# An attention and expert block: the output projection as three short-format products with split operands, behind the projected head

**Profile.** How to read it: one execution, slowest core, us unless ns; L and a number is a source line. 1 busy time by engine, 2 the same in 40 slices (tenths; PEclk the granted TensorE clock), 3 DMA queues, 4 the chain that set the end, 5 groups by cost and what they waited for, 6 DMA issues and landing times.

```text
span 821.0 us, 12348 instructions
## 1 busy us (share of the span) xinstructions
PE 758.6 (92%) x3882; PEld 622.2 (76%) x3882; DVE 538.8 (66%) x1692; ACT 458.0 (56%) x1148; POOL 429.0 (52%) x337
## 2 busy tenths in 40 slices
PE   4819999999999999989999999999989989998997
PEld 2517788888788888878888887888876767776674
DVE  3328877668878787887877778787765115453264
ACT  4517777767787667678757777786544212221110
POOL 0414445546345557854636884554732706656384
PEclk9959999999999999999999999999997999999999
DMA  8960840000000501100040100221349549997761
GB/s 302 282 120 1 280 152 1 1 1 1 2 1 0 180 19 42 37 22 1 1 154 23 44 34 7 71 90 65 115 119 282 129 127 253 294 281 136 185 206 52
DMA packets 61808, 84.47 MB, mean 103 GB/s; under 512 B 5768, under 2 KB 49685, under 8 KB 61744
## 3 DMA queue, kind: packets, MB, share of 16 engines
q1 hardware_dynamic: 52912, 74.04, 29.5%
q0 software_dynamic: 7680, 8.95, 5.6%
q10 hardware_dynamic: 1152, 0.69, 0.3%
HBM read 54.88 MB, written 33.51 MB: 108 GB/s over the span
## 4 chain that ended last, share of the span: by engine, by line
PE 67%; DVE 13%; ACT 8%; DMA 5%; issue 4%; SPq 3%; ACTq 0%; DVEq 0%
PE PJ L1258 18%; PE OUT L1356 10%; PE U L1345 5%; PE U L1311 5%; PE U L1502 4%; PE U L1334 4%; DMA xin<-in_dram 4%; PE U L1447 3%; PE OUT L1447 3%; PE U L1258 3%; PE U L1310 3%; PE U L1346 3%; ACT U L530 2%; DVE prob L926 2%; DMA xe<-slot_rows 2%
## 5 line engine op out<-in xcount | busy, mean ns | idle before, releaser
L719 POOL TENSOR_TENSOR qsw<-qsw,sinT 128x512 f32<-128x512 f32 x96 | 124.8, 1300 | 222.8 <-ACT qsw L517 222.2
L530 ACT ACTIVATE U<-U,nmax 128x128 f32<-128x128 f32 (+1 forms) x256 | 99.2, 388 | 103.1 <-DVE nmax L916 103.0
L916 DVE CUSTOM_DVE_ANT_0 U<-U,mask 128x128 f32<-128x128 f32 (+1 forms) x256 | 86.7, 380 | 70.6 <-PE U L1311 69.9
L1356 PE MATMUL OUT<-wo,oT 128*128 128x256 f32 x512 | 131.5, 380 | 0.0
L1258 PE MATMUL PJ<-hT_hi,w_hi 128*128 128x512 f32 x256 | 112.8, 441 | 0.8 <-issue 0.8
L1258 PE MATMUL PJ<-hT_hi,w_lo 128*128 128x512 f32 x256 | 101.7, 397 | 0.0
L1258 PE MATMUL PJ<-hT_lo,w_hi 128*128 128x512 f32 x256 | 101.7, 397 | 0.0
L1345 PE MATMUL U<-pT,vN 128*128 128x256 f32 x256 | 78.2, 387 | 23.0 <-ACT pT L538 22.4
L926 DVE TENSOR_SCALAR prob<-U,rinv 128x128 f32<-128x128 f32 (+1 forms) x256 | 95.0, 413 | 4.5
L723 POOL TENSOR_TENSOR qr<-qr,qsw 128x512 f32<-128x512 f32 x64 | 82.4, 1288 | 26.0 <-DVE qr L904 22.7
L1356 PEld LDWEIGHTS OUT<-wo,oT 128*128 128x128 f32 x512 | 87.6, 191 | 6.6
(11 more groups left out here) (201 smaller groups left out, 1607.8 us busy)
## 6 DMA issues: line engine op xcount, KB each, us to landing
wgu<-in_dram SPq DMA_DIRECT2D x32, 352.0 KB, 9.3
expert_sum<-blank SPq DMA_DIRECT2D x3, 2176.0 KB, 17.3
wd<-in_dram SPq DMA_DIRECT2D x16, 352.0 KB
slot_rows<-blank SPq DMA_DIRECT2D x1, 4624.0 KB, 30.1
xe<-slot_rows SPq DMA_DIRECT2D x16, 289.0 KB, 6.5
late_sums<-expert_sum SPq DMA_DIRECT2D x9, 512.0 KB, 9.6
wraw<-in_dram SPq DMA_DIRECT2D x8, 512.0 KB, 13.5
bcm<-mod_rows SPq DMA_DIRECT2D x8, 512.0 KB, 6.9
```

What stands on the lines that cost most here:

```text
L530: last = act.activation(U[n % 3][:, a:z], U[n % 3][:, a:z], ACT.Exp, scale=-1.0, bias=nmax[:, n % 4, j:j + 1], accum_out=rsum[:, n % 4, j: ...
L719: pool.tensor_tensor(pair3(qsw[:, n % NQSW, :]), pair3(qsw[:, n % NQSW, :]), both(sinT[:, :]), ALU.mult).then_inc(t2_done, 1)
L916: last = dve.tensor_tensor_reduce(out=U[n % 3][:, a:z], in0=U[n % 3][:, a:z], in1=mask[:, a:z], scale=-float(HD) ** -0.5, scalar=3.4e38, o ...
L1356: last = pe.matmul(OUT[b][:, t * H:(t + 1) * H], oT[:, n % NOT, t * PN:(t + 1) * PN], wo[:, head, :], start=(head == 0 and t == 0), stop=( ...
```

**Starting point.**

| what | value |
|---|---|
| median of three runs | 824.34 us (823.82 to 826.87) |
| the profiled execution: its own time | 823.17 us |
| the profiled execution: span of the trace | 821.0 us |
| TensorE matmuls, busy | 758.6 us (92% of the span), 3882 instructions |
| TensorE weight loads, busy | 622.2 us (76%), 3882 instructions |
| VectorE, busy | 538.8 us (66%) |
| ScalarE, busy | 458.0 us (56%) |
| GpSimd, busy | 429.0 us (52%) |
| chain that ended last, TensorE's share | 67% of the span |
| output projection, matmuls | 512 instructions, 131.5 us busy, 380 ns each |
| mean granted TensorE clock | 0.979 of full speed |

**Task.**

```python
# x: 8 sequences x 256 tokens x 256 features, float32
h = layernorm(x) * (1 + ca) + sa                 # ca, sa, ga, ...: modulation rows, one set per sequence
qkv = h @ W_pack                                 # 256 -> 16 heads q, 8 heads k, 8 heads v, each 128 wide
q, k = rope(q), rope(k)
k, v = causal_conv2(k, conv_k), causal_conv2(v, conv_v)
scores = q @ k.T / sqrt(128)                     # two q heads share one k and v head; window of 128 keys
out = softmax(mask(scores)) @ v                  # (tokens, 16 * 128)
x = x + ga * (out @ W_o)                         # W_o: 16 heads x 128 -> 256: the output projection
h = layernorm(x) * (1 + cb) + sb
x = x + gb * moe(h)                              # 32 experts, top 4, and a shared expert
```

**Change tried.** The output projection of a unit was two float32 products of 128x256 (four matmul instructions in the trace). It becomes six products in the short format float32r: high head output with high weights, high with low, low with high, for each of two token tiles. ScalarE rounds the head output to its high half and VectorE subtracts to get the low half, where VectorE made one copy before. The output weights are split the same way, in four parts of four heads, at steps 1, 9, 15 and 21 of the first pair (high half on ScalarE, low half on VectorE one step later); the splits of the last five parts of the projection weights move from steps 0, 2, 4, 6, 8 to 0, 3, 5, 7, 13. On TensorE the output projection moves from behind the weighted values to the end of the step, behind the projected head. The ring of head outputs has two buffers instead of four. Declarations of semaphores are left out below.

```diff
@@ -43,7 +43,9 @@
 NSUM = 3
 ROW = H + E + 1
 TOKEN = H + E
-NQSW, NOT = 3, 4
+NQSW, NOT = 3, 2
+WO_PARTS = 4
+WO_HEADS = NH // WO_PARTS
 
 
 def adaln_block(nc, x, w_pack, w_o, conv_k, conv_v, w_norm, w_router, w_gate, w_up, w_down, sw_gate, sw_up,
@@ -108,8 +110,13 @@
         rows8.close()
         prob = sb("prob", [PN, 2, 3 * PN], F32, att)
         pT = sb("pT", [PN, 2, 3 * PN], F32, att)
-        oT = sb("oT", [PN, NOT, S], F32, att)
-        wo = sb("wo", [PN, NH, H], F32, att)
+        oT_hi = sb("oT_hi", [PN, NOT, S], F32R, att)
+        oT_lo = sb("oT_lo", [PN, NOT, S], F32R, att)
+        wo_hi = sb("wo_hi", [PN, NH, H], F32R, att)
+        wo_stack = ExitStack()
+        wo = sb("wo", [PN, NH, H], F32, wo_stack)
+        wo_stack.close()
+        wo_lo = sb("wo_lo", [PN, NH, H], F32R, att)
         xin = sb("xin", [PN, TT, H], F32, att)
         nmax = sb("nmax", [PN, 4, 2], F32, att)
         rsum = sb("rsum", [PN, 4, 2], F32, att)
@@ -316,6 +323,9 @@
             p, l = divmod(n, UNITS)
             return p + 1, l
 
+
+        W_STEPS = (0, 3, 5, 7, 13)
+        WO_STEPS = (1, 9, 15, 21)
         STEPS = range(-LEAD, NU + 3)
         block = ctx.enter_context(nc.Block())
 
@@ -536,6 +546,15 @@
                 if n >= 2:
                     act.wait_ge(pv_ps, n - 1)
                 act.activation(pT[:, n % 2, :], U[n % 3][:, 0:3 * PN], ACT.Copy).then_inc(pt_done, 1)
+
+            def head_high(n):
+                act.wait_ge(pv_ps, n + 1)
+                act.activation(oT_hi[:, n % NOT, :], U[n % 3][:, 0:S], ACT.Copy).then_inc(ot_hi_done, 1)
+
+            def wo_high(k):
+                heads = slice(k * WO_HEADS, (k + 1) * WO_HEADS)
+                act.wait_ge(ld_wo, 16)
+                act.activation(wo_hi[:, heads, :], wo[:, heads, :], ACT.Copy).then_inc(wo_hi_done, 1)
 
             def v_rows(G):
                 act.wait_ge(vt_ps, G + 1)
@@ -631,14 +650,18 @@
                     v_rows(n // 4)
                 if 0 <= n + 3 < NU:
                     project(n + 3)
+                if 0 <= n - 2 < NU:
+                    head_high(n - 2)
                 if 0 <= n < NU:
                     exps_of(n)
                 if 0 <= n - 1 < NU:
                     transposed(n - 1)
                 if n % 4 == 2 and n + 2 < NU:
                     k_tap((n + 2) // 4)
-                if 0 <= n < 10 and n % 2 == 0:
-                    w_high(W_FIRST + n // 2)
+                if n in W_STEPS:
+                    w_high(W_FIRST + W_STEPS.index(n))
+                if n in WO_STEPS:
+                    wo_high(WO_STEPS.index(n))
                 if n == 11:
                     act.wait_ge(ld_wr, 32)
                     act.activation(wr_hi[:, :, :], wr[:, :, :], ACT.Copy).then_inc(wr_hi_done, 1)
@@ -927,8 +950,15 @@
                 last.then_inc(norm_done, 1)
 
             def head_out(n):
-                dve.wait_ge(pv_ps, n + 1)
-                dve.tensor_copy(oT[:, n % NOT, :], U[n % 3][:, 0:S]).then_inc(ot_done, 1)
+                dve.wait_ge(ot_hi_done, n + 1)
+                dve.tensor_tensor(oT_lo[:, n % NOT, :], U[n % 3][:, 0:S], oT_hi[:, n % NOT, :].bitcast(F32),
+                                  ALU.subtract).then_inc(ot_done, 1)
+
+            def wo_low(k):
+                heads = slice(k * WO_HEADS, (k + 1) * WO_HEADS)
+                dve.wait_ge(wo_hi_done, k + 1)
+                dve.tensor_tensor(wo_lo[:, heads, :], wo[:, heads, :], wo_hi[:, heads, :].bitcast(F32),
+                                  ALU.subtract).then_inc(wo_lo_done, 1)
 
             def w_low(n):
 
@@ -1050,8 +1080,10 @@
                 dve.tensor_tensor(carry[:, 0, :], carry[:, TT - 1, :], chosen[:, TT - 1, :], ALU.add).then_inc(carried, 1)
 
             def first_pair(n):
-                if n % 2 == 1 and n < 10:
-                    w_low(W_FIRST + n // 2)
+                if n - 1 in W_STEPS:
+                    w_low(W_FIRST + W_STEPS.index(n - 1))
+                if n - 1 in WO_STEPS:
+                    wo_low(WO_STEPS.index(n - 1))
                 if n == 2:
                     dve.wait_ge(rows_done, 1)
                     bounded_gate(0)
@@ -1352,9 +1384,14 @@
                 if l < 2 and p > 0:
                     pe.wait_ge(yg_done, 2 * (p - 1) + (b + 1))
 
+                if p == 0:
+                    pe.wait_ge(wo_lo_done, head // WO_HEADS + 1)
                 for t in range(2):
-                    last = pe.matmul(OUT[b][:, t * H:(t + 1) * H], oT[:, n % NOT, t * PN:(t + 1) * PN], wo[:, head, :],
-                                     start=(head == 0 and t == 0), stop=(head == NH - 1), skip_group_check=True)
+                    tile = slice(t * PN, (t + 1) * PN)
+                    for i, (o, w) in enumerate(((oT_hi, wo_hi), (oT_hi, wo_lo), (oT_lo, wo_hi))):
+                        last = pe.matmul(OUT[b][:, t * H:(t + 1) * H], o[:, n % NOT, tile], w[:, head, :],
+                                         start=(head == 0 and t == 0 and i == 0), stop=(head == NH - 1 and i == 2),
+                                         skip_group_check=True)
                 if head == NH - 1:
                     last.then_inc(y_ps, 1)
 
@@ -1451,7 +1488,6 @@
             for n in STEPS:
                 if n == 3:
                     pe.wait_ge(rows_done, 1)
-                    pe.wait_ge(ld_wo, 16)
                 if n == UNITS:
                     pe.wait_ge(wr_lo_done, 1)
                     pe.wait_ge(fills, 6)
@@ -1461,8 +1497,6 @@
                     scores(n)
                 if 0 <= n - 2 < NU:
                     weighted_v(n - 2)
-                if 0 <= n - 3 < NU:
-                    output(n - 3)
                 if 0 <= n - 1 < NU:
                     p_transpose(n - 1)
                 if 0 <= n < NU:
@@ -1471,6 +1505,8 @@
                         v_transpose(n // 4)
                 if n + LEAD < NU:
                     project(n + LEAD)
+                if 0 <= n - 3 < NU:
+                    output(n - 3)
                 if n == NU - 2:
                     pe.wait_ge(pj_dve, NU)
                     pe.wait_ge(sw_lo_done, SW_PARTS)
```

More of the change, by code:

```diff
@@ L231, in adaln_block @@
             sem(n) for n in ("silu_done", "sct_ps", "sct_done", "mod_ps", "rows_done", "mod_done", "modt_ps", "modt_done"))
-        w_hi_done, w_lo_done, wr_hi_done, wr_lo_done, fills = (
-            sem(n) for n in ("w_hi_done", "w_lo_done", "wr_hi_done", "wr_lo_done", "fills"))
+        w_hi_done, w_lo_done, wo_hi_done, wo_lo_done, wr_hi_done, wr_lo_done, fills = (
+            sem(n) for n in ("w_hi_done", "w_lo_done", "wo_hi_done", "wo_lo_done", "wr_hi_done", "wr_lo_done", "fills"))
         dve_own, act_own, pool_own = sem("dve_own"), sem("act_own"), sem("pool_own")
@@ L240, in adaln_block @@
             sem(n) for n in ("pj_ps", "pj_act", "pj_dve", "t2_done", "rope_done", "k0_done", "kc_done", "vt_ps", "vn_done"))
-        sc_ps, sneg_done, exp_done, rinv_done, norm_done, pt_ps, pt_done, pv_ps, ot_done = (
-            sem(n) for n in ("sc_ps", "sneg_done", "exp_done", "rinv_done", "norm_done", "pt_ps", "pt_done", "pv_ps", "ot_done"))
+        sc_ps, sneg_done, exp_done, rinv_done, norm_done, pt_ps, pt_done, pv_ps, ot_hi_done, ot_done = (
+            sem(n) for n in ("sc_ps", "sneg_done", "exp_done", "rinv_done", "norm_done", "pt_ps", "pt_done", "pv_ps", "ot_hi_done", "ot_done"))
         y_ps, yg_done, x1_done, var2, std2_done, h2_done, rms_done, xn_done, base_done = (
```

**Forecast.** The prediction took TensorE to set the pace in the attention stage: about 20 us saved there, less 6 us for new work on ScalarE and VectorE, net 14 us, giving 810 us, range 799 to 822.

**After the run.** New time over old: 1.0047, so close to no change.

The changed kernel takes 829.89 us (median of 42 runs, 821.86 to 839.96), the kernel before on the same chips 824.59 us (42 runs). The ratio is 1.0047, with a 95% interval of 1.0029 to 1.0064: the change makes the kernel slower by about 4 us. The ratio compares only the executions in the faster of two states that the chip shows (32 and 41 of the 42; their medians are 828.4 and 824.6 us). I had forecast 810.

The account below looks back on a forecast made before the run.

Parts of the forecast that it names:

- the 20 us that I counted for TensorE: Output projection in the attention stage: 0.16 us less TensorE time per unit, over 128 units, saves about 20 us.
- The size of the saving for one unit: Output projection of one unit: six short-format instructions at 0.12 us, 0.71 us, replace four taking 0.87; 0.16 us less.
- multiply it by all 128 units: Attention stage: the step saves what TensorE saves while other engines keep up, so 128 units give about 20 us.
- The 6 us for the new work elsewhere: Attention stage: 6 us given back for VectorE holding TensorE up more and for four weight splits in the first pair.
- the strongest way to the other side: Hand-over PSUM, ScalarE, VectorE delays VectorE 0.2 us in each of 128 units: 26 us against 20, ending near 830.
- The weight splits: First pair: four added splits where the start already hangs on VectorE, priced within the 6 us given back.
- The place of the projection: End of TensorE's step: the later place removes no work but lets the projected head reach ScalarE earlier.

**Why the prediction was wrong.**

The change made the kernel 0.47% slower (ratio 1.0047; medians 829.89 against 824.59 us), where I had forecast 14 us less. The main cause: of the 20 us that I counted for TensorE only 6.7 us reach the end, and the splits that the short format needs cost more than that. With TensorE's part nearly alone (no split of the head output, its low half left out, the output weights split while VectorE had nothing to do) the kernel took 0.9919 of the time before, 6.7 us less. Adding the split of the head brought it to 1.0013, 7.7 us more; adding the weight splits at their place in the first pair brought it to 1.0047, 2.8 us more. Added in the other order, the weight splits cost 5.1 us (to 0.9981) and the split of the head 5.4 us. The 95% intervals reach about 3 us to either side (1.5 us for the whole change), so the sum of 10.5 us is firmer than its parts, and 2.8 us alone is not clear of the noise. The stage times of the traces give the same order: 6.7 us gained, 7.6 and 4.9 us lost.

**The size of the saving for one unit was right.** I had put six short products at 0.71 us against 0.87; the trace shows 0.72 us, 0.12 us from start to start.

**The step that failed was to multiply it by all 128 units**, on the ground that a plain step is 3.91 us long and TensorE is busy for all of it. In such steps the saving does come out: the last four steps of the third pair, which carry no extra work, took 16.02 us in the kernel before, 15.40 with TensorE's part alone, and 13.64 with one short product in place of three, which takes a further 0.47 us a unit off TensorE. But most steps are not like that. With TensorE's part alone the nine steps of the third pair with little or no extra work gained 2.3 us; 22 others, nearly all with norms, gates, router work or the next pair's preparation, went from 97.2 to 97.7 us and gained nothing. In seven of these (units 67 to 73) the chain of waits lies on VectorE and ScalarE and only 1.6 us of it on TensorE; they took 33.08 us before, 33.06 with TensorE's part alone and 33.15 with one product. Behind the router's logits the chain ran on TensorE before, and with TensorE's part alone through VectorE's choice of the experts: another branch took over (units 85 to 87 took 15.44 us before and 16.23 then). That TensorE's work stands in the chain of waits is not enough: the chain of the kernel before runs through the output projection in 23 of the 32 units, yet one product instead of three shortened the stage by 28.0 of 60 us. TensorE's busy share of 92% of the span did not show this either.

**The 6 us for the new work elsewhere was too small.** It stood for the hand-over of the head from ScalarE to VectorE and for the weight splits together; the runs put them at 10.5 us by the ratios. I had also named the hand-over as the strongest way to the other side, 0.2 us in each unit, 26 us against the 20 saved, ending near 830 us. That the time came out at 829.89 us is luck: VectorE waited for ScalarE's rounded head for 39.8 us in all, 0.31 us a unit on average, but most of that did not lengthen the kernel, just as most of the 20 us did not shorten it. The split of the head costs 7.6 us by the stage times, in three places:

- In the first pair 3.1 us (131.64 against 128.59 us from the landing of the input to unit 32, both with the output weights split while VectorE waited for that input), of which up to 0.9 us can be due to the clock, which was at half for 8.3 and 6.6 us behind the landing.
- In the later pairs 2.6 us. With ScalarE's copy kept and VectorE no longer waiting for it, the 22 steps of the third pair fell from 99.1 to 97.1 us: there it is the wait, not the 0.39 us of ScalarE. In the last steps of the pair, without extra work, the wait was a steady 0.33 us and those steps still gained (16.02 to 15.50 us); in others ScalarE was at other work first, and VectorE waited for up to 1.9 us (2.9 in the first pair). In return its waits for scores fell from 68.8 to 41.6 us. The 2.6 us hide some of the price: without the split the clock fell to half behind the logits of two of the three later pairs, 1.5 us each, and with it in none, so that without these drops the price would be near 5.6 us (an estimate).
- Behind the last head 2.0 us (10.57 against 8.57 us). Here it is ScalarE's order: with its copy kept and VectorE not waiting for it, the end still took 10.60 us. Its timeline and VectorE's at the end of the loop, changed kernel:

```profile
606.07 0.39 ACT L552 ACTIVATE oT_hi<-U 128x256 fp32r<-128x256 f32 x1 [3.65 <-PE U L1378]
606.47 1.28 ACT L675 ACT_TABLE_LOAD   x1
606.48 0.42 DVE L954 TENSOR_TENSOR oT_lo<-U,oT_hi 128x256 fp32r<-128x256 f32 x1 [4.04 <-ACT oT_hi L552]
607.76 0.60 ACT L675 ACTIVATE sg<-PJ 128x512 f32<-128x512 f32 x1
...
609.00 0.68 DVE L975 TENSOR_TENSOR yg<-OUT,bcm 128x512 f32<-128x512 f32 x1
```

and the same in the kernel before:

```profile
601.23 1.28 ACT L652 ACT_TABLE_LOAD   x1
602.52 0.60 ACT L652 ACTIVATE sg<-PJ 128x512 f32<-128x512 f32 x1
...
604.14 0.42 DVE L931 COPY oT<-U 128x256 f32<-128x256 f32 x1 [4.20 <-PE U L1346]
604.49 0.68 DVE L1147 TENSOR_TENSOR hs<-PJ,sg 128x512 f32<-128x512 f32 x1
605.08 0.69 DVE L945 TENSOR_TENSOR yg<-OUT,bcm 128x512 f32<-128x512 f32 x1
```

Before, ScalarE loaded the table of the next function and computed with it while TensorE was still at the last heads. Now ScalarE first waits 3.65 us for the last head that it has to copy, and table, function and VectorE's gate follow one after the other. The Trainium skill's page "ScalarE: Activation LUTs" (What ACT_TABLE_LOAD costs) puts a switch at about 1283 ns for the load and 1380 ns more for a drain. The trace agrees with the load (1.28 us). A drain of that size is not in it: the copy ends at 606.46 us, the load starts at 606.47, and the next function starts at 607.76.

**The weight splits were priced too low and put in the wrong place.** Early in the first pair much of the chain hangs on VectorE and ScalarE. Parts of that chain in the changed kernel (start us, us):

```profile
61.18 1.65 DVE wo_lo L960
...
71.93 1.67 DVE w_lo L967
...
78.20 0.94 ACT w_hi L569
```

Each split stands in the chain with up to 1.67 us. Moving the four splits of the output weights to the step in which VectorE waits for the second pair's input, and the others back to their old steps, gave 5.0 us of the first pair back with the split of the head (136.60 to 131.64 us) and 5.2 us without it (133.80 to 128.59). Which of the two moves did it was not tried.

**The place of the projection made no difference that shows.** With the projection back behind the weighted values alone, the ratio was 1.0067 (1.0031 to 1.0102), no better than the whole change. I had counted nothing for it. The smaller ring of head outputs was not tried alone; in TensorE's order the output projection of unit n-2 stands before the weighted values of unit n, for which the next copy into that buffer waits, so it adds no wait.

What stays open: with TensorE's part alone the granted clock fell to half behind the router's logits in two of the three later pairs (1.5 us each, so some 3 of the missing 13 us), and in none of the kernel before or of the changed one. What decides it was not found.

**What to carry to other kernels.**

Read the step length over a whole period before multiplying a saving by the number of steps: the plain steps may be the minority, and in the others a branch just as long takes over as soon as one engine is relieved. Making one engine's work cheaper by splitting its operands moves work to two others and ties them together; ask where in their fixed order the new copy stands, what it makes wait behind it, and what follows the last one. Preparation that is needed once belongs where an engine waits for data anyway.

**What the runs showed of the hardware.**

A busy TensorE can lose its clock. Behind 24 matmuls of 34 columns, 0.11 us apart, with TensorE recorded as busy throughout (411.00 to 421.23 us without the head split), the granted clock of the next 3.70 us was 0.54 of full speed, so for nearly all of it at 1.2 GHz (0.50 from 417.90 to 421.10), and matmuls of 512 columns started 0.43 us apart instead of 0.23. It came in all three router steps of the loop without the head split and with the copy that VectorE does not wait for, in two of three with TensorE's part alone and with the projection in its old place, in one of three with one product, and in none of the kernel before, the changed kernel or the one with the output weights split in step 0. Such a drop costs 1.5 us where TensorE sets the pace, and nothing that shows where it does not: with one product, 6.8 us at half clock lay within seven steps that took 33.15 us, against 33.08 in the kernel before. The logits themselves ran at clock 1.00 in all of them, and what decides between them was not found. The Trainium skill's page "TensorE: Matmul & The Clock Gate" (What's actually happening) says that the gate lets either half or all of the clock's pulses through. The trace agrees with the two levels.

A short-format product of 256 columns started 0.12 us after the one before it, each with its own weight load, against 0.22 us for each of the two instructions of a float32 product of the same width.
